# Masks, projections and two delta projections placed elsewhere in TensorE's order

**Trace summary.** One profiled execution on the slowest core, in us unless ns is written; L12 is line 12 of the kernel. 1 busy time (PEld: TensorE's weight loads), 2 busy tenths in 40 slices (PEclk: granted clock), 3 DMA queues, 4 the chain that ended last, 5 costly groups with the idle time before them and its releaser, 6 DMA issues.

```text
span 547.6 us, 10085 instructions
## 1 busy us (share of the span) xinstructions
PE 482.3 (88%) x3844; PEld 293.9 (54%) x3844; DVE 441.5 (81%) x892; ACT 268.8 (49%) x414; POOL 301.6 (55%) x225
## 2 busy tenths in 40 slices
PE   7998989999999989999788887798867777879996
PEld 3776667686777777767332233233323233336774
DVE  4578778676668756676978999989999999998653
ACT  1336555546455633665795546335443433431733
POOL 3248301301200011468415899989999999993571
PEclk8999998888879999999895799898999998999989
DMA  7000000000000000000009843444554345100011
GB/s 219 4 0 21 5 23 2 2 22 2 3 23 3 4 0 2 1 1 2 0 10 394 354 177 160 153 154 156 228 230 153 155 178 205 77 0 1 2 39 40
DMA packets 14402, 43.84 MB, mean 80 GB/s; under 512 B 3017, under 2 KB 10834, under 8 KB 12306
## 3 DMA queue, kind: packets, MB, share of 16 engines
q1 hardware_dynamic: 13538, 42.67, 20.6%
q10 hardware_dynamic: 816, 0.53, 0.3%
HBM read 40.78 MB, written 1.31 MB: 77 GB/s over the span
## 4 chain that ended last, share of the span: by engine, by line
PE 45%; DVE 22%; issue 14%; POOL 10%; ACT 7%; DMA 1%; POOLq 0%; DVEq 0%; ACTq 0%
DVE hst L1075 8%; PE bk L466 6%; PE bk L733 6%; PE bk L460 6%; PE bk L748 5%; PE bk L1221 5%; POOL hC L1151 4%; PE bk L719 3%; DVE xnT L280 3%; ACT bk L1310 3%; DVE dBu L1054 3%; POOL powers L294 2%; ACT g L871 2%; DVE stats L255 1%; POOL dBu L1135 1%
## 5 line engine op out<-in xcount | busy, mean ns | idle before, releaser
L1151 POOL TENSOR_TENSOR hC<-hst,rows 128x1024 f32<-128x1024 f32 x62 | 144.5, 2350 | 14.1 <-DVE hst L1075 11.3
L1075 DVE TENSOR_TENSOR_SCAN hst<-bk,dBu 128x1024 f32<-128x1024 f32 x64 | 144.8, 2280 | 1.7 <-POOL dBu L1135 1.6
L1221 PE MATMUL bk<-hC,ident 128*128 128x512 f32 x256 | 125.1, 623 | 2.7 <-ACT ysb L1300 1.8
L1310 ACT ACTIVATE bk<-delta,aneg 128x1024 f32<-128x1024 f32 x64 | 71.4, 1118 | 93.0 <-DVE hst L1075 92.9
L287 POOL TENSOR_TENSOR veps<-mv,lneps 128x4 f32<-128x4 f32 x24 | 5.7, 239 | 162.4 <-DVE mv L259 162.3
L1221 PEld LDWEIGHTS bk<-hC,ident 128*128 128x128 f32 x256 | 50.6, 200 | 53.9 <-issue 41.8
L541 ACT ACTIVATE rows<-bk 128x512 f32<-128x512 f32 x64 | 37.7, 591 | 59.8 <-PE bk L460 59.8
L871 ACT COPY g<-bk 128x512 f32<-128x512 f32 x64 | 37.9, 592 | 54.6 <-PE bk L733 54.6
L1201 PE MATMUL bk<-s,sel 96*128 96x512 bf16 x100 | 33.4, 419 | 33.3 <-DVE dBu L1054 30.7
L1054 DVE TENSOR_TENSOR dBu<-bk,du 128x1024 f32<-128x1024 f32 x50 | 60.2, 1204 | 2.8 <-PE bk L1201 2.8
L598 DVE TENSOR_REDUCE smax<-bk 128x4 f32<-128x512 f32 x64 | 43.6, 682 | 9.8 <-PE bk L719 9.7
(11 more groups left out here) (176 smaller groups left out, 759.0 us busy)
## 6 DMA issues: line engine op xcount, KB each, us to landing
rows<-c_rows SPq DMA_DIRECT2D x16, 2048.0 KB, 7.1
rows<-c_rows SPq DMA_DIRECT2D x4, 1024.0 KB, 9.6
x<-in_x_dram SPq DMA_DIRECT2D x4, 256.0 KB, 5.2
out_dram<-x SPq DMA_DIRECT2D x4, 256.0 KB, 2.3
rows<-rows SPq DMA_DIRECT2D x4, 144.0 KB, 2.5
wmoe<-in_w_dram ACTq DMA_DIRECT2D x2, 256.0 KB, 5.2
rows<-rows SPq DMA_DIRECT2D x4, 108.0 KB, 2.3
wup<-in_upT_dram SPq DMA_DIRECT2D x1, 256.0 KB
```

The source lines that it names most:

```text
L1075: nc.vector.tensor_tensor_scan(hst[k % 3][:, :], dA[k % 2][:, :], dBu[k % 3][:, :], 0.0, ALU.mult, ALU.add).then_inc(m2["scan"], 1)
L1151: nc.gpsimd.tensor_tensor(hC[k % 4][:, :], hst[k % 3][:, :], crep[:, k % 12, :], ALU.mult).then_inc(m2["hC"], 1)
L1221: last = nc.tensor.matmul(bk01[:, r * CH:(r + 1) * CH], ident[:, :], hC[k % 4][:, r * CH:(r + 1) * CH], start=(k % NS == 0), stop=(k % NS ...
L1310: nc.scalar.activation(dA[k % 2][:, :], delta[:, i, :], ACT.Exp, scale=aneg[:, h * NS + n:h * NS + n + 1]).then_inc(m2["dA"], 1)
```

**Timings so far.**

| what | us |
|---|---|
| time before, median of 3 (lowest, highest) | 544.5 (542.49, 547.45) |
| the profiled execution, its own time | 549.32 |
| the profiled execution, span | 547.6 |
| busy in the span: TensorE, VectorE, GpSimd, ScalarE | 482.3, 441.5, 301.6, 268.8 |
| scores of the first and of the last tile begin at | 47.1, about 178 |
| steps of the scan, roughly | 285 to 490 |

**Computes.**

```python
x = x + 0.5 * _L0_ffn_ref(_layernorm(x), ...)          # mixture of experts
x = x + _L0_attn_ref(_layernorm(x), ...)               # windowed attention, 16 heads of 8
x = x + 0.5 * _L0_ffn_ref(_layernorm(x), ...)
x = x + 0.5 * _L1_ffn_ref(_layernorm(x), ...)          # ternary weights
x = x + _L1_attn_ref(_layernorm(x), ...)               # selective scan, 16 states
x = x + 0.5 * _L1_ffn_ref(_layernorm(x), ...)
...
def _L0_attn_ref(x, w_qkv, w_out, b_out):
    qkv = jnp.einsum('bsi,oi->bso', x, w_qkv)
    ...
    scores = jnp.einsum('bhqd,bhkd->bhqk', q, k) / jnp.sqrt(jnp.asarray(HD, x.dtype))
    allowed = (j <= i) & (i - j < WINDOW)
    scores = jnp.where(allowed[None, None], scores, jnp.asarray(-jnp.inf, x.dtype))
    attn = jax.nn.softmax(scores, axis=-1)
    ctx = jnp.einsum('bhqk,bhkd->bhqd', attn, v)
    ...
def _L1_attn_ref(x, in_proj_w, ...):
    ...
    delta = jax.nn.softplus(delta @ dt_proj_w.T + dt_proj_b)
    y = _selective_scan(x_b, delta, a, b, c)   # h = exp(delta*a)*h + delta*b*u;  y = sum over states of h*c
```

**Modification.** In attention, only group 0 has its mask ahead of the scores; the mask of group 1 goes right behind the scores, those of groups 2 and 3 behind the products of groups 0 and 1 with the values. The next chunk's transposes, Q and V go behind the products of group 1 with the values (Q one tile later than before, transposes and V later in the same tile); K moves from tile 2 to tile 3 of a chunk and stays at the tile's start. ScalarE's copies follow. In the scan the delta projection of unit 2 goes from state 3 to state 7 of batch 1's first unit, and two skip products go two states later.

```diff
@@ soften (VectorE)
                 if j == 0:
                     dve.wait_ge(at["s"], t + 1)
-                if j == JG - 1:
-                    dve.wait_ge(at["masked"], t + 1)
+                else:
+                    dve.wait_ge(at["masked"], t * (JG - 1) + j)
@@ scores (TensorE)
-                                                    start=(j == JG - 1 and a == 0), stop=(j < JG - 1), skip_group_check=True)
+                                                    start=(j > 0 and a == 0), stop=(j == 0), skip_group_check=True)
                 last.then_inc(at["s"], 1)
-                mask_behind(t)
+                mask_behind(t, 1)
@@ the order of TensorE
             pe.wait_ge(set_attn, 1)
-            for j in range(JG - 1):
-                mask_scores(0, j)
+            mask_scores(0, 0)
             scores(0)
+            mask_behind(0, 2)
             project_v(0)
+            mask_behind(0, 3)
             for t in range(NT):
                 c, i = t // TPC, t % TPC
                 ahead = c + 1 < NC
-                if ahead and i == 1:
-                    transpose_x(c + 1)
-                if ahead and i == 2:
+                if ahead and i == 3:
                     project_k(c + 1)
-                if ahead and i == 3:
-                    project_v(c + 1)
                 prob_t(t, 0)
                 prob_t(t, 1)
                 if t + 1 < NT:
                     mask_scores(t + 1, 0)
-                    mask_scores(t + 1, 1)
...
                 prob_t(t, 2)
                 if t > 0:
                     project(t - 1)
-                if ahead and i == 1:
-                    project_q(c + 1)
                 if t + 1 < NT:
-                    mask_scores(t + 1, 2)
                     scores(t + 1)
...
                 values(t, 0)
+                if t + 1 < NT:
+                    mask_behind(t + 1, 2)
                 values(t, 1)
+                if t + 1 < NT:
+                    mask_behind(t + 1, 3)
+                if ahead and i == 1:
+                    transpose_x(c + 1)
+                if ahead and i == 2:
+                    project_q(c + 1)
+                if ahead and i == 3:
+                    project_v(c + 1)
                 prob_t(t, 3)
@@ the order of ScalarE
                 probs(t, 0)
                 probs(t, 1)
                 probs_t(t, 0)
-                if ahead and i == 1:
-                    take_x(c + 1)
-                if ahead and i == 2:
+                if ahead and i == 3:
                     take_k(c + 1)
-                if ahead and i == 3:
-                    take_v(c + 1)
                 probs(t, 2)
...
                 probs_t(t, 2)
                 if ahead and i == 1:
+                    take_x(c + 1)
+                if ahead and i == 2:
                     take_q(c + 1)
+                if ahead and i == 3:
+                    take_v(c + 1)
@@ scan
-        Z_STEP = [0, 7, NS + 3, NS + 11]
+        Z_STEP = [0, 7, NS + 7, NS + 11]
@@ scan, the order of TensorE
-                if n == (7 if i > 0 else 13):
+                if n == (9 if i > 0 else 13):
                     add_skip(i, 0)
-                if n == (11 if i > 0 else 15):
+                if n == (13 if i > 0 else 15):
                     add_skip(i, 1)
```

More of the change, by code:

```diff
@@ L701, in mask_scores, with mask_behind @@
                                  start=True, stop=False, skip_group_check=True)
-            def mask_behind(t):
+            def mask_behind(t, j):
                 first = int(t % TPB == 0)
-                nc.tensor.matmul(bank[JG - 1][:, :].rearrange("p (a k) -> p a k", a=HPG), identb[:, :],
+                nc.tensor.matmul(bank[j][:, :].rearrange("p (a k) -> p a k", a=HPG), identb[:, :],
                                  mask1[:, first:first + 1, :].to_broadcast([P, HPG, P]),
```

**Estimate beforehand.** TensorE was taken to set the pace in attention, busy 80.75 of 85 us at mean clock 0.86. Gains of 6 (clock), 2 (waits) and 0.5 (scan) summed to 8.5 us, giving 536 us, between 528 and 543.5.

**Outcome.** Change in run time: -0.44%.

The changed kernel takes 541.76 us, median of 20 executions (539.63 to 543.91), the kernel before beside it 544.59 us (540.05 to 549.38): ratio 0.9956, 95% interval 0.9936 to 0.9976. The medians differ by 2.8 us; the ratio says 0.44%, or 2.4 us, with an interval of 1.3 to 3.5 us. (Ratios leave out executions in the slow state and are not formed from the two medians.) So the change is faster, but by far less than one per cent. The profiled execution of after took 541.29 us, close to the median of its kind; that of before, on which the prediction rests, took 549.32 us, one of the longest of its kind.

A forecast was written before the change was run, and what follows sets the result against it.

The forecast's parts named there:

- the term of the waits: Attention: transposes' waits on ScalarE's exponentials, 5.1 us over the stage, fall to 2 us with only K's copy left; counted 2 us.
- The prediction's own mechanism: Attention: the transposes' waits arise in tiles where ScalarE copies a late projection ahead of the third exponential; 5.1 us over the stage.
- The clock term: Attention: masks and projections put among narrow products remove about half of TensorE's 24 us at half clock, giving back 6 us.
- the prediction's own price: Attention: work taking 24 us at TensorE's half clock, 1.2 GHz, would take 12 us at 2.4 GHz.
- The scan: Scan: delta projection four states later relieves TensorE at the batch's start; VectorE's 2.0 us wait for B's spread; counted 0.5 us.
- the prediction's doubt about GpSimd: Scan: GpSimd is nearly as full, so of VectorE's 2.0 us wait only 0.5 us was counted as gain.
- The strongest way to the other side: Attention: later Q delays GpSimd's masked queries, TensorE waits before three chunks' scores, spells only move: 545 us or slightly more, 548.

**Why the prediction was wrong.**

The prediction gave 536 us, a gain of 8.5 us, in three terms: 6 us from low-clock spells of TensorE that go, 2 us from waits for ScalarE that go, 0.5 us in the scan. The kernel took 541.76 us where before took 544.59: a gain of 2.8 us. The direction was right, the size was three times too large.

In what follows a low spell is a stretch in which TensorE's granted clock stands at half, 1.2 GHz. Attention's 16 tiles are measured from the start of one tile's scores to that of the next, which gives 15 lengths. The old order of attention was traced three times, in the kernel before twice and once with only the scan part changed; the new one twice, in the full change and in its attention part alone.

**The main cause.** The new order keeps TensorE's clock up in attention, but the moved masks make every tile longer and take much of that back. Attention's 15 tiles take 125.2 us in both traces of the new order, all at full clock. The old order takes 127.0, 128.1 and 131.5 us in three traces, of which low spells are 4.5, 5.6 and 8.9 us; without them it would take 122.6 us. So the change gains those 4.5 to 8.9 us and loses 2.6 us to an order that is longer in itself, by waits. With only the masks moved the 15 tiles took 127.8 us, 5.2 us more than the old order at full clock, and the kernel 1.0021 of before (0.9990 to 1.0053); the projections give 2.6 us back. With only the projections moved, the masks left where they were, the 15 tiles took 121.5 us and the kernel 0.9862 of before, a gain of 1.4% (0.8 to 1.9).

**The step that failed: the term of the waits, counted as 2 us less.** The prediction reasoned that the change adds no work to this stage, and put the new places of the masks at no cost. For the projections, from which it was read, the term was about right: moved alone they make the 15 tiles 2.3 us shorter at full clock (122.6 to 120.3 us, with the one spell that was left taken out). But the masks moved alone make them 5.2 us longer, and both together 2.6 us longer. No work was added, but cover was taken away. In the old order TensorE had two masks to do between the transposes of group 0 and those of group 2, and just there ScalarE copies group 0's transposes out and computes group 2's exponential. The chain of waits of before at this place, in a tile without projections at full clock (start, duration, what):
```profile
175.77 1.07 PE bk L733 x8
176.83 0.43 PE bk L699 x2
177.26 0.30 PE bk L774
177.56 0.65 PE bk L733 x4
```
The chain stays on TensorE: transposes of groups 0 and 1, two masks, the context's transpose, the transposes of group 2. The chain of waits of after, at the same place:
```profile
159.93 0.60 PE bk L733 x4
160.53 0.02 issue
160.56 0.03 ACT g L874
160.58 0.46 issue
161.04 0.64 ACT g L868
161.68 0.04 issue
161.72 0.66 PE bk L733 x4
```
Now it leaves TensorE behind group 0's transposes, goes through ScalarE's copy (L874) and exponential (L868), and TensorE stands idle for 0.40 us before group 2. From group 0's transposes to group 2's it is 1.79 us in both (175.77 to 177.56, 159.93 to 161.72): ScalarE's path just fitted behind TensorE's work before, and now sets this time alone. VectorE, which waits for the late mask, is not in this chain. The work that used to fill this time stands further up, ahead of group 3's transposes. That the place of group 1's mask is what matters was tested: with it alone put back ahead of the scores, a tile without projections fell from 7.66 to 7.34 us, the 15 tiles from 125.2 to 121.2 us, and the kernel took 0.9875 of before. TensorE's wait for the exponentials over the whole of attention (group of the transposes, the last numbers are the wait) rose where the prediction had it fall, here for before (5.8 and 6.5 us in the other two traces of the old order), the full change, the masks moved alone and the projections moved alone:
```profile
L733 PE MATMUL bk<-ident,g 128*128 128x128 f32 x236 | 41.1, 315 | 7.0 <-ACT g L865 6.9
L733 PE MATMUL bk<-ident,g 128*128 128x128 f32 x236 | 35.1, 281 | 8.6 <-ACT g L868 8.6
L733 PE MATMUL bk<-ident,g 128*128 128x128 f32 x248 | 36.3, 279 | 12.0 <-ACT g L868 12.0
L733 PE MATMUL bk<-ident,g 128*128 128x128 f32 x256 | 39.5, 288 | 5.1 <-ACT g L865 4.9
```
The prediction's own mechanism (ScalarE copies a late projection ahead of an exponential) fits what the projections do: a chunk's four tiles take 33.7 us in the old order at full clock and 33.0 with the projections moved, 35.3 with the masks moved alone and 34.4 with both.

**The clock term: a right size by luck.** The prediction counted 24 us at half clock in the stage and expected half of it to go, for 6 us. In the traces all of it went. But the 24 us were those of one execution, of 549.32 us, at the low end of the clock, with a spell in 7 tiles; the other two traces of the old order have spells in 5 and 4. And the spells cost less than half the time that they last: in that execution 8.9 us, where the prediction's own price would make 12 us of all 24, as part of the slower work falls into time in which TensorE waited anyway (of tile 6, 0.55 us idle with a spell and 0.82 without). What the spells cost is 4.5 to 8.9 us in three traces, and the 6 us lie among them. The prediction gave the clock's return to masks and projections together; in the traced executions the masks alone left no spell and the projections alone one. The mean clocks over the whole span and all executions are alike too: 0.956 with the projections moved, 0.957 with the masks, 0.958 with both, against 0.945 for the kernel before. (The full change has 0.952 and its scan part alone 0.943, so the scan part seems to lower this mean.) The change's 20 executions also lie closer together than those of before, 539.63 to 543.91 against 540.05 to 549.38 us. Why either suffices stays open.

**The scan.** Counted with 0.5 us; the stage shows 1.4 us (197.7 us on average in six traces with the old place, from 196.1 to 198.4, and 195.9 and 196.6 with the new one). VectorE's wait for the spread of B, 2.0 us in the stretch looked at, fell to nothing; that for GpSimd's product rose there from 1.1 to 2.1 us in the full change, so the prediction's doubt about GpSimd had some ground.

**The strongest way to the other side** (GpSimd's masked queries come late and hold the scores, the spells only move) did not happen: no low spell was left among the tiles of the new order's traces, and no wait of the scores for GpSimd shows there.

**The sum.** 5.6 us for the spells of a usual execution (the kernel before traced again, 544.49 us), less 2.6 us for the longer order, less 0.5 us because two masks that stood ahead of the first scores (0.3 us less there) now follow the last (0.8 us more), and 1.4 us in the scan: 3.9 us. Measured are 2.8 us by the medians and 2.4 by the ratio, interval 1.3 to 3.5. The rest is not settled; other stages vary too from trace to trace, whatever the order: a spell right behind attention, which costs 1.7 us, stands in one trace of the new order and not in the other, and the stretch ahead of the first scores takes 45.0 to 47.1 us, that behind the scan 53.6 to 55.3 us.

**What to carry to other kernels.**

Set the traced execution's own time beside the spread of the others before anything in it is priced: here the trace to argue from was 4.7 us above its median, more than the change was worth. Price a new order of work at full clock first, tile by tile: an instruction that is moved to fill one gap was often covering another engine's copy or exponential where it stood, and a move that leaves busy time alone can still cost idle time in each tile. And where a change has two parts with one aim, run each alone: here the projections moved alone gave 1.4%, the whole change 0.4%.

**What the runs showed of the hardware.**

The same code showed low-clock spells in tiles 4, 6, 7, 8, 10, 11 and 12 of one execution, in 1, 2, 10, 11 and 13 of the second and in 6, 7, 9 and 12 of the third (there only the scan part was changed). The time of the kernel before follows the mean granted clock: 56 executions from 539.72 us at 0.957 to 549.16 us at 0.936, correlation -0.96. A spread of 9 us in a kernel of 545 us was not expected.

The Trainium skill, page "TensorE: Matmul & The Clock Gate", Part 1, says that the gate judges the engine's activity in a window that is free-running, so that the point at which the clock changes varies from run to run of the same kernel. The traces agree that the places vary, with the three lists of tiles above; that a free-running window is the reason, they cannot show.

In the trace that the prediction used, the spell at 112.5 us followed a stretch in which TensorE was busy 2.79 of 2.90 us, by the records, mostly with products 9 columns wide and beside them with transposes. Four more spells that were followed back begin at the same place of a tile, within 0.4 us of the end of the products of groups 2 and 3 with the values: at about 102.3 us of the same trace, 164.1 of the second, 154.0 of the third and 157.2 with the projections moved. Masks or projections placed among these narrow products removed nearly all spells from the traced tiles, and the one that was left with the projections moved is in a tile that gets none of them. What of that work counts was not measured.

The same page of the Trainium skill, section "HAM oscillation — how this bites in real kernels", explains a falling clock by gaps in which the engine is idle. The measurement differs from that here: in the 2.90 us ahead of the spell at 112.5 us the records leave 0.11 us of idle time.
